# Graph network kernel on one core: transposed edge features kept in 2 KB pieces, and a reordered fetch in the second layer's terms

## The edit

The two turned features are stored so that the four tiles of one feature of one group lie side by side in memory (2 KB). Reads follow that order: in the term stage the features come by two issues of ScalarE's queue, one for each group of the pair, in place of one issue of SyncE's, and `pick_sh` is built for the new order of rows in layer 3. In the term stage TensorE loads both window registers at the start of a pair.

```diff
@@ load_constants
-                v.tensor_scalar(sh_place[:, j:j + 1], place[:, :], -float(j * NS), None, ALU.add)
+                v.tensor_scalar(sh_place[:, j:j + 1], place[:, :], -float(j), None, ALU.add)
-            v.tensor_copy(kj_f[:, :], kj[:, :])
+            v.tensor_scalar(kj_f[:, :], kj[:, :], float(K), None, ALU.mult)
@@ layer0_messages, SyncE, keep
-                    sp.dma_start(to.rearrange("(q g c) e -> q c g e", g=G, c=n)[bass.ds(q, 1), :, :, :]
+                    sp.dma_start(to.rearrange("(q c g) e -> q c g e", g=G, c=n)[bass.ds(q, 1), :, :, :]
                                  .rearrange("q c g e -> (q c) g e"), of).then_inc(kept.sems[s], 16)
@@ layer1_terms
-        row_in.use(SLOTS, 1)
+        row_in.use(SLOTS, 2)
...
-            def load(u, s):
-
-                wait_apart(m, sp, summed.sem, summed.before_reuse(u, SLOTS))
-                sp.dma_start(ef_t[:, s, :, :], m.ef_t.rearrange("(g c) e -> c g e", c=P)[:, bass.ds(u * 2, 2), :]
-                             ).then_inc(row_in.sems[s], 16)
-
...
-            in_step(sp, pairs, SLOTS, (1, load_places), (0, load))
+            in_step(sp, pairs, SLOTS, (1, load_places))
...
             def sums(u, s):
+                windows = [window_register(nc, pe, m.window_a, u * 2 + n, W) for n in range(2)]
...
                 for n in range(2):
-                    window = window_register(nc, pe, m.window_a, u * 2 + n, W)
                     for j in range(G):
                         at = (n * G + j) * P
                         last = pe.matmul(sum_ps[s % 2][:, j, n, :], oh_t[:, s % 2, at:at + P],
-                                         m.table[:, bass.ds(window, 1), :].rearrange("p w f -> p (w f)"),
+                                         m.table[:, bass.ds(windows[n], 1), :].rearrange("p w f -> p (w f)"),
                                          start=False, stop=True, skip_group_check=True)
...
+            def load(u, s):
+
+                act.wait_ge(summed.sem, summed.before_reuse(u, SLOTS))
+                for n in range(2):
+                    act.dma_start(ef_t[:, s, n, :], m.ef_t.rearrange("(q c g) e -> g c q e", c=NEF, g=G)[:, :, bass.ds(u * 2 + n, 1), :]
+                                  .rearrange("g c q e -> g c (q e)")).then_inc(row_in.sems[s], 16)
+
             made_too.start(act)
-            in_step(act, pairs, SLOTS, (0, take))
+            in_step(act, pairs, SLOTS, (0, take), (SLOTS, load))
```

## What the kernel has to compute

```python
# layer 1 (edge_features = edge_attr_32)
msg_input = jnp.concatenate([h[rows], h[cols], edge_features], axis=-1)
hidden = jax.nn.gelu(msg_input @ W1 + b1, approximate=False)
messages = hidden @ W2 + b2
out = jax.ops.segment_sum(messages, rows, num_segments=n)
# layer 3 (sh = edge_attr_16)
xg = x[src]
vals = coeff[None, :] * xg[:, ki] * sh[:, kj]
msg = jnp.zeros((sh.shape[0], D_OUT), dtype=x.dtype).at[:, ko].add(vals)
out = jnp.zeros((x.shape[0], D_OUT), dtype=x.dtype).at[dst].add(msg)
```

## The kernel as it stood

| | us |
|---|---|
| median of three runs | 9,712.89 |
| lowest and highest | 9,702.02, 9,719.68 |
| the profiled execution | 9,706.17 |
| its span in the trace | 9,704.4 |
| PE busy in the span | 8,703.6 |
| DVE busy in the span | 7,223.2 |
| ACT busy in the span | 4,621.7 |
| message stage, own matmuls L1285: PE busy | 652.2 |
| term stage, table matmuls L1554: PE busy | 585.7 |
| term stage, feature matmuls L1547: PE busy | 206.9 |

### One profiled run, no edit

The page is one execution under the profiler, slowest core; times in us unless marked ns, Lnnn a source line. Parts: engine busy times, 40 slices in busy tenths (PEclk is TensorE's granted clock), DMA queues, the critical chain, the costliest instruction groups (busy, mean ns, idle before and its releaser), DMA issues. The chain is left out here.

```text
span 9704.4 us, 295345 instructions
## 1 busy us (share of the span) xinstructions
PE 8703.6 (90%) x73830; PEld 7834.6 (81%) x73831; DVE 7223.2 (74%) x20459; ACT 4621.7 (48%) x11021; POOL 3987.5 (41%) x3959
## 2 busy tenths in 40 slices
PE   5489999999968888799899989999799886999998
PEld 4279888888857777799688889998788775998997
DVE  9667777777768787799855569999676555777886
ACT  0067767777756566400522246665434554323454
POOL 0057777777734444300077720000002774004774
PEclk9999999999989999999999999998899999999998
DMA  9966666666669999988288866663788676565446
GB/s 399 427 224 234 230 229 230 232 233 233 229 196 348 344 348 345 309 276 275 64 281 280 278 206 183 183 184 100 252 312 272 209 209 127 175 203 153 121 121 97
DMA packets 1688133, 2268.66 MB, mean 234 GB/s; under 512 B 400426, under 2 KB 1157074, under 8 KB 1675282
## 3 DMA queue, kind: packets, MB, share of 16 engines
q1 hardware_dynamic: 1444626, 1592.16, 50.5%
q0 software_dynamic: 243456, 675.91, 21.5%
HBM read 1014.10 MB, written 1253.25 MB: 234 GB/s over the span
## 5 line engine op out<-in xcount | busy, mean ns | idle before, releaser
L834 POOL DMA_INDIRECT edges_by_dst<-x_nodes,o_index x1664 | 1710.7, 1028 | 560.3 <-issue 393.9
L1896 POOL DMA_INDIRECT node_table<-h_by_src,d_index x568 | 541.1, 953 | 1970.1 <-DVE d_index L1907 1788.3
L1951 ACT ACTIVATE d_onehot<-d_onehot_bf 128x512 f32<-128x512 bf16 x1136 | 766.0, 674 | 791.8 <-DVE d_onehot_bf L1913 567.3
L1582 POOL DMA_INDIRECT hidden_by_src<-segment_sums,c_index x568 | 589.5, 1038 | 973.1 <-DVE segment_sums L1530 792.2
L1896 POOL DMA_INDIRECT node_table<-g_by_src,d_index x568 | 542.4, 955 | 848.5 <-DVE d_index L1907 643.5
L1324 POOL DMA_INDIRECT messages_by_src<-segment_sums,a_index x568 | 563.0, 991 | 640.3 <-DVE segment_sums L1256 427.0
L1285 PE MATMUL a_own_ps<-node_table,segment_sums 128*128 x4544 | 652.2, 287 | 181.4 <-ACT segment_sums L1312 116.0
L1285 PEld LDWEIGHTS a_own_ps<-node_table,segment_sums 128*128 128x128 f32 x4544 | 552.3, 192 | 314.7 <-issue 311.4
L745 PE MATMUL o_look_ps<-node_table,o_onehot_t 98*128 98x196 f32 x3328 | 781.4, 360 | 15.6 <-DVE segment_sums L635 11.9
L1816 ACT ACTIVATE f_out<-f_own_ps 128x256 f32<-128x256 f32 (+1 forms) x1136 | 376.0, 331 | 782.3 <-PE f_own_ps L1801 782.3
L1981 PE MATMUL d_sum_ps<-node_table,d_onehot 128*128 128x128 f32 x4544 | 635.5, 286 | 121.1 <-DMA node_table<-h_by_src,d_index 104.0
(11 more groups left out here) (228 smaller groups left out, 22164.7 us busy)
## 6 DMA issues: line engine op xcount, KB each, us to landing
a_rows_in<-edges_by_dst SPq DMA_DIRECT2D x568, 360.0 KB
edges_by_dst<-node_table SPq DMA_DIRECT2D x99, 2048.0 KB, 47.3
b_rows_in<-messages_by_src SPq DMA_DIRECT2D x568, 258.0 KB
messages_by_src<-node_table SPq DMA_DIRECT2D x416, 352.0 KB
e_hidden<-hidden_by_src SPq DMA_DIRECT2D x568, 256.0 KB
h_by_src<-f_out SPq DMA_DIRECT2D x568, 256.0 KB
hidden_by_src<-node_table SPq DMA_DIRECT2D x416, 349.5 KB
f_places<-sloc_rows SPq DMA_DIRECT2D x284, 256.0 KB, 3.6
```

Source lines behind the costliest of these rows:

```text
L834: pool.indirect_dma_start(m.by_a, bass.IndirectOffsetOnAxis(ap=index[:, k, j:j + 1], axis=0), rows[:, k, j, 0:SENT], None).then_inc(sent.s ...
L1582: pool.indirect_dma_start(m.by_b1, bass.IndirectOffsetOnAxis(ap=index[:, s, n:n + 1], axis=0), out[:, s, n, :, :].rearrange("p g f -> p (g ...
L1896: pool.indirect_dma_start(other[:, k, :, :].rearrange("p g c -> p (g c)"), None, source, bass.IndirectOffsetOnAxis(ap=index[:, k, :], axis ...
L1951: act.activation(oh[:, k % 2, :, :], oh_bf[:, k % 2, :, :].rearrange("p n g -> p g n"), ACT.Copy).then_inc(widened.sem, 1)
```

## Measured

Change in run time: +0.29%.

| | before | after |
|---|---|---|
| median, us (16 runs each) | 9,712.3 | 9,741.35 |
| lowest and highest | 9,698.1, 9,733.98 | 9,728.8, 9,757.18 |
| span of the profiled execution | 9,704.4 | 9,727.1 |

The ratio is 1.0029 with a 95% interval of 1.0022 to 1.0036: the kernel became slower by 0.3%, 29 us by the medians.

The account below looks back on a forecast made before the run. The prediction took full DMA engines to bound the message stage and PE, busy 769 of 803 us, the term stage. Its sum was 9,713 - 57 - 22 = 9,634 us, range 9,550 to 9,712 us.

Parts of the forecast that it names:

- so they fit, four pairs ahead: Term stage: moved feature loads cost ScalarE about 2 x 0.38 us beside its 0.60 us copy, within 2.35 us waiting a pair.
- The store: Message stage: 48 pieces of 2 KB for 192 of 512 B save 0.1 us a group, 57 us.
- The registers: Term stage: loading both window registers at the head of a pair brings back 22 us.
- The cap: Term stage: at most the 34 us of idle PE can come back.
- The strongest way to slower: Term stage: register loads at a pair's head not hidden, 131 us more; 9,844 us if the message stage saves nothing.

## Review

### Why the prediction missed

The forecast was 9,634 us, in a range of 9,550 to 9,712 us; 9,741 us were measured, an outcome that had been given a chance of 0.11.

**The main cause.** The change wrote the feature loads of layer 1's term stage (`layer1_terms`) with an outermost dimension of 4, and the chip dealt each such load to 4 of its 16 DMA engines. Spreading the same pieces from the same addresses, on the same queue, over all 16 took the kernel from 9,741 to 9,622 us and the term stage from 884 to 757 us. That version had four issues a pair instead of two; with four issues as well, but an outermost dimension of 2, the kernel took 10,152 us and the stage 1,310 us. The traces count 4, 16 and 2 semaphore packets for an issue. They do not name the engines, but the stage's time follows this count while the queue, the pieces and the addresses stay.

The Trainium skill states this rule, in "DMA: Bandwidth & Descriptors", section "Why a DMA increments its semaphore by 16 and not by 1": the number of engines is the largest one up to 16 that divides the slowest dimension, other than 1, of both access patterns. The traces here agree, with the 4, 16 and 2 above.

An estimate by engine shows why an average share hid it. It takes all other DMA work as spread evenly over the 16 engines, which the trace does not show. In the packet records of the trace a feature piece of 512 B takes 27 ns, so the stage's 72,704 pieces are 1,963 us of engine time. All DMA work of the stage is 0.71 x 884 x 16 = 10,040 us, so everything else is (10,040 - 1,963) / 16 = 505 us on each engine. Four engines carry 491 us more: 996 us in a stage of 884 us, a share of 1.13 (the message stage, with all engines full, shows 1.01). The other twelve stand at 0.57. For 2 engines the same sum gives 0.49 x 1,310 x 16 = 10,270, (10,270 - 1,963) / 16 + 982 = 1,501 us in 1,310 us, 1.15.

**The step that failed: "so they fit, four pairs ahead".** The prediction asked of the moved loads only what they cost ScalarE: 2 x 0.38 us of issue beside a 0.60 us copy. The size was too low, since both issues took 1.25 us a pair when undisturbed, but they did fit: with all 16 engines at work the stage was 757 us with the loads on ScalarE's queue, and 757 us with the register loads moved and the feature loads left as they were before. And ScalarE was not what slowed the kernel: with the changed loads put on SyncE's queue it took 9,738 us. The cost lay on the DMA engines. The prediction never asked how many of them the new pattern uses, and so put this cost at nothing without a reason. The loss is 884 - 757 = 127 us, and it stands in no term and in no rival of the prediction.

**The store: right, its size in part by luck.** The prediction took 0.1 us a group, 57 us, for 48 pieces of 2 KB in place of 192 of 512 B, an estimate between nothing and 0.28 us. The message stage (`layer0_messages`) lost 64 us in the changed kernel (1,197 to 1,133 us) and 56 us in the kernel before with only the store and the order of the addresses changed. The packet records size it: in that stage 192 x 28.0 ns = 5.38 us of engine time a group became 48 x 89.2 ns = 4.28 us, which over 16 engines and 568 groups is 39 us; the 2,880 B reads beside them went from 140.3 to 133.4 ns each, another 128 x 6.9 ns / 16 x 568 = 31 us, which the prediction did not have. Its reading that small pieces are not visibly dearer per byte came from the mean rates of whole stages, and took the term stage for one of pieces up to 2 KB; that stage also moves 36,045 packets of 4,096 B. By the packet records of the message stage before, 512 B pieces took 28.0 ns and 2,880 B reads 140.3 ns, 56 and 50 ns a KB, and the new 2 KB pieces 45. That the DMA engines bound the stage before and after (share 1.01) held. ScalarE's wait for the stores in the whole stage only fell from 406.4 to 308.5 us: it was never the gain to be had.

**The registers: right sign, half the size.** 22 us were taken for loading both window registers at the head of a pair, with 34 us of idle PE as the most that could come back. With this change alone the kernel took 9,669.7 us against 9,715.5 us, 46 us less, and the term stage 757 us against 803 us. The cap was false: PE's busy time itself fell, from 769 to 753 us. Taken apart, the feature and the table matmuls were busy for 793 us before and 791 us then, so it is their overlap in the records that grew. Ends of matmuls are modelled in the trace, and part of a stop had been counted as busy. The weight loads' stops for issue, 77 us in that stage, were the better bound.

**The strongest way to slower: not the one.** It was that the register loads would be exposed at the head of a pair, 131 us. The stop for issue ahead of the table matmuls fell from 77 to 0.2 us with the registers alone changed, and the one at the head of a pair rose only from 10 to 20 us, half of that once, at the stage's start. So nearly all of their cost is hidden; the head of a pair comes right behind the 16 table matmul instructions of the pair before, and that these are what hides it fits but was not isolated. The slowing came from the part held to be free.

Put together, with terms from the stages: 9,712 - 64 (store) - 46 (registers) + 127 (four engines) = 9,729 us, beside 9,741 us measured; the 12 us between are not accounted for. The kernel with 16 engines, 9,622 us, shows that without this one step the forecast of 9,634 us would have come close, though with the registers' gain at twice its term. The stretch ahead of the two stages alone differs by up to 19 us from one profiled run to the next, so the last 10 us of such a sum say nothing.

### What to carry to other kernels

When an access pattern is rearranged, read its outermost dimension: it decides how many DMA engines carry the transfer, and here two patterns of the same bytes and pieces differed fourfold. In a profile, divide a queue's semaphore packets (packets less data pieces) by its issues; a stage that waits for a DMA while the mean DMA share has fallen (here from 0.82 to 0.71) is the sign. A cost on a shared resource is not covered by a price for the engine that issues the work. A register load that stands between a short batch of matmuls and a long one may be better put behind the long one; here that took 46 us off 284 pairs.

### What the runs showed of the hardware that was not expected

- A load with an outermost dimension of 4 wrote 4 semaphore packets, one of 2 wrote 2, one of 32 or 128 wrote 16; with both register loads at the head of a pair the stage took 884, 1,310 and 757 us.
- Where the loads were late, the issue itself took longer: two issues of ScalarE's queue went from 1.25 us to 3.91 us, and single ones up to 2.98 us. With the loads over 16 engines no single one on that queue took over 0.74 us.
- An issue of 128 pieces on 4 engines took ScalarE's queue 547 ns, one of 64 pieces on 16 engines 333 ns, and one of 64 pieces on 2 engines 795 ns (medians; the shortest were 536, 322 and 511 ns).
- In the message stage, with the DMA engines full, a piece of 512 B took 28 ns of engine time and one of 2 KB 89 ns: a quarter of the pieces, each four times as long, saved about a fifth of their own time, not three quarters.
